# Attention with a feed-forward layer: row maxima ten units ahead instead of twelve, their rows in three transfers, side tasks in other units

## The diff under test

The lead goes from 12 to 10 units, so that before batch 0 there are 5 pairs of maxima (40 tiles) instead of 6 (48), and in the last batch units 4 and 5 take maxima too. `max1` goes from unit 4 to 6, `max0` from 12 to 14, `proj` from 6 to 5 and `v` from 14 to 15. The two transposes of maxima stand in the middle of their unit, as the other tasks do, and no longer at its end. VectorE's three steps after them move accordingly, and before batch 0 the transpose comes after the first two tiles of the fifth pair instead of after all eight. The three parts leave by three transfers of two rows each, not by six of one row.

```diff
-LEAD = 12
+LEAD = 10
...
-    AT = {"norm1": 2, "outT": 3, "max1": 4, "proj": 6, "q": 7, "k": 9, "norm0": 10, "max0": 12, "v": 14}
+    AT = {"norm1": 2, "outT": 3, "proj": 5, "max1": 6, "q": 7, "k": 9, "norm0": 10, "max0": 14, "v": 15}
...
-        late = TASK.get(u, "").startswith("max")
-        RING += [("exp", n), ("exp", n + 1)] + ([] if late else task) + [("exp", n + 2), ("exp", n + 3)] + (task if late else [])
+        RING += [("exp", n), ("exp", n + 1)] + task + [("exp", n + 2), ("exp", n + 3)]
...
-            for parity in range(2):
-                for n in range(PARTS):
-                    row = RG * parity + TAIL + n
-                    sp.dma_start(q_tail[c][row:row + 1, half * HP:(half + 1) * HP, :],
-                                 max_part[half][HP * ST * parity:HP * ST * (parity + 1), n, :]).then_inc(mrow_in[half], 16)
+            for n in range(PARTS):
+                row = TAIL + n
+                sp.dma_start(q_tail[c][row:row + RG + 1:RG, half * HP:(half + 1) * HP, :],
+                             max_part[half][:, n, :]).then_inc(mrow_in[half], 16)
...
-                pe.wait_ge(mrow_in[u // (UNITS // 2)], 96 * b + 96)
+                pe.wait_ge(mrow_in[u // (UNITS // 2)], 48 * b + 48)
...
             for t in range(ST):
                 for slot in range(2):
                     score_max(0, 0, pair, t, slot)
-            if pair == HP:
-                pe.wait_ge(misc_rd, PRO - 1)
-                t_max(0, 0, spare_bank)
+                if pair == HP and t == 0:
+                    pe.wait_ge(misc_rd, PRO - 1)
+                    t_max(0, 0, spare_bank)
...
                 chunk(b, c, u, 0, ahead)
-                if task and not task.startswith("max"):
+                if task:
                     side_task(b, c, u, task)
                 chunk(b, c, u, 1, ahead)
-                if task.startswith("max"):
-                    side_task(b, c, u, task)
...
         for pair in range(LEAD // 2):
             for n in range(2 * ST):
                 maximum(0, pair, n // 2, n % 2)
-            if pair == HP:
-                max_rest1(0, 0, spare_bank)
-                max_part2(0, 0, PRO - 1)
-                max_part3(0, 0)
+                if pair == HP and n == 2:
+                    max_rest1(0, 0, spare_bank)
+                elif pair == HP and n == 3:
+                    max_part2(0, 0, PRO - 1)
+                elif pair == HP and n == 4:
+                    max_part3(0, 0)
...
-                    if before.startswith("max") and t < 2:
-                        mb, half = (b + 1, 0) if before == "max0" else (b, 1)
-                        if t == 0:
-                            max_part2(mb, half, tasks_before(b, u - 1))
-                        else:
-                            max_part3(mb, half)
+                    if task.startswith("max") and t == 2:
+                        max_rest1(*maxima_of(b, task), task_bank(b, u))
+                    elif task.startswith("max") and t == 3:
+                        max_part2(*maxima_of(b, task), count)
+                    if before.startswith("max") and t == 0:
+                        max_part3(*maxima_of(b, before))
...
-                    if u >= UNITS - 2:
-                        first_norm(u - DRAIN + 2)
-                if task == "max0":
-                    max_rest1(b + 1, 0, task_bank(b, u))
-                elif task == "max1":
-                    max_rest1(b, 1, task_bank(b, u))
+                    if u >= UNITS - (DRAIN - 2):
+                        first_norm(u - 2)
```

More of the change, by code:

```diff
@@ L572, in e_max @@
             if b >= 1:
-                act.wait_ge(mrow_in[half], 96 * b)
+                act.wait_ge(mrow_in[half], 48 * b)
             nc.scalar.copy(max_part[half][:, 0, :], bank[0:HALF * ST, 0:P]).then_inc(mpart1, 1)
@@ L628, in body @@
                 exps(b, u, (0, 1))
-                if task and not task.startswith("max"):
+                if task:
                     side_copy(b, c, u, task)
                 exps(b, u, (2, 3))
-                if task.startswith("max"):
-                    side_copy(b, c, u, task)
                 if u == HALF:
@@ L687, in normalise, with maxima_of @@
             last.then_inc(misc_rd, 1)
+        def maxima_of(b, task):
+            return (b + 1, 0) if task == "max0" else (b, 1)
         def stats(b, t):
```

## The computation

```python
x = layernorm(x + attention(x, w_qkv, w_out))      # x: 16 batches x 512 tokens x 128, 16 heads of 8
x = layernorm(x + mixture_of_experts(x))           # 8 experts, top 2

def attention(x, w_qkv, w_out):
    q, k, v = split_heads(x @ w_qkv)
    p = softmax(q @ k.T / sqrt(8))                 # per head 512 x 512
    return merge_heads(p @ v) @ w_out
```

## Where the time went without the edit

| | |
|---|---|
| median of 3 runs | 1010.51 us (1009.93 to 1013.52) |
| the profiled execution | 1012.04 us |
| its span | 1010.2 us |
| TensorE busy | 959.9 us, 95% |
| VectorE busy | 871.4 us, 86% |
| ScalarE busy | 708.7 us, 70% |
| GpSimd busy | 254.2 us, 25% |

### One profiled run, no edit

How to read it: one execution, slowest core, us unless ns; L and a number is a source line. 1 busy time by engine, 2 the same in 40 slices (tenths; PEclk the granted TensorE clock), 3 DMA queues, 4 the chain that set the end, 5 groups by cost and what they waited for, 6 DMA issues and landing times. The chain is left out here.

```text
span 1010.2 us, 18752 instructions
## 1 busy us (share of the span) xinstructions
PE 959.9 (95%) x6840; PEld 364.7 (36%) x6840; DVE 871.4 (86%) x1899; ACT 708.7 (70%) x1398; POOL 254.2 (25%) x277
## 2 busy tenths in 40 slices
PE   3799999999999999999999999999999889999993
PEld 1122333232333323232323333332322256678673
DVE  4789999999998999999999989999998478917697
ACT  2037878878887888787888878788878675344455
POOL 4102031312213030313122230303011000076376
PEclk9999999999999999999999999999999999999997
DMA  4933535354554635353645545353401070411475
GB/s 138 228 74 116 117 117 120 125 125 145 115 147 106 160 120 117 116 118 117 136 133 110 155 115 151 118 127 116 107 25 32 1 212 2 178 50 38 142 218 162
DMA packets 104700, 119.99 MB, mean 119 GB/s; under 512 B 14240, under 2 KB 85280, under 8 KB 104608
## 3 DMA queue, kind: packets, MB, share of 16 engines
q1 hardware_dynamic: 102048, 111.89, 40.9%
q0 software_dynamic: 2560, 6.90, 2.7%
HBM read 61.86 MB, written 56.10 MB: 117 GB/s over the span
## 5 line engine op out<-in xcount | busy, mean ns | idle before, releaser
L654 DVE TENSOR_REDUCE neg_max<-max_ps 128x1 f32<-128x512 f32 x1024 | 650.3, 679 | 64.3 <-PE max_ps L418 58.1
L543 ACT ACTIVATE probs<-ring_ps 128x512 f32<-128x512 f32 x1024 | 540.6, 601 | 143.1 <-PE ring_ps L436 142.9
L418 PE MATMUL max_ps<-k_main,q_main 64*128 64x512 bf16 x1024 | 379.8, 394 | 7.5 <-DMA k_tail<-qk_rows 6.3
L436 PE MATMUL ring_ps<-q_tail,k_tail 64*128 64x512 bf16 x1024 | 318.5, 379 | 0.8 <-DMA q_tail<-max_part 0.8
L426 PE MATMUL ring_ps<-q_main,k_main 64*128 64x512 bf16 x1024 | 309.3, 382 | 1.7 <-ACT probs L543 1.2
L447 PE MATMUL pv_ps<-probs,v_ones 128*32 128x512 f32 x2048 | 273.1, 605 | 0.8 <-ACT probs L543 0.8
L426 PEld LDWEIGHTS ring_ps<-q_main,k_main 64*128 64x128 bf16 x1024 | 70.1, 94 | 271.1 <-ACT probs L543 224.2
L418 PEld LDWEIGHTS max_ps<-k_main,q_main 64*128 64x128 bf16 x1024 | 95.8, 94 | 129.5 <-DVE neg_max L654 80.5
L436 PEld LDWEIGHTS ring_ps<-q_tail,k_tail 64*128 64x128 bf16 x1024 | 95.2, 95 | 17.4 <-DMA q_tail<-max_part 1.6
L329 POOL TENSOR_TENSOR z_stage<-z,attn_out 128x512 f32<-128x512 f32 x15 | 19.4, 1296 | 296.7 <-issue 274.3
L447 PEld LDWEIGHTS pv_ps<-probs,v_ones 128*32 128x32 f32 x2048 | 40.3, 108 | 80.1 <-ACT probs L543 49.8
(11 more groups left out here) (177 smaller groups left out, 821.9 us busy)
## 6 DMA issues: line engine op xcount, KB each, us to landing
qk_rows<-part SPq DMA_DIRECT2D x96, 384.0 KB, 3.3
q_main<-qk_rows SPq DMA_DIRECT2D x64, 256.0 KB
k_main<-qk_rows SPq DMA_DIRECT2D x64, 256.0 KB
sum_rows<-zero_row SPq DMA_DIRECT2D x16, 512.0 KB, 3.4
x1T<-sum_rows SPq DMA_DIRECT2D x32, 256.0 KB, 3.4
x_rows<-z SPq DMA_DIRECT2D x16, 272.0 KB, 3.4
xT<-in_xT POOLq DMA_DIRECT2D x16, 256.0 KB, 5.3
z<-in_L_attn_x SPq DMA_DIRECT2D x16, 256.0 KB, 8.3
```

The lines of the kernel that those rows point to most:

```text
L418: nc.tensor.matmul(max_ps[:, n % BANKS, :], q_main[c][rows, pair, t * P:(t + 1) * P], k_main[c][rows, pair, :], start=True, stop=True).the ...
L436: nc.tensor.matmul(exp_bank(b, n), k_tail[c][rows_of(j % 2), 2 * g + j // 2, t * P:(t + 1) * P], q_tail[c][rows_of(j % 2), 2 * g + j // 2, ...
L543: nc.scalar.activation(probs[u % 2][:, j, :], exp_bank(b, n), ACT.Exp, scale=SCALE).then_inc(exp_done, 1)
L654: nc.vector.tensor_reduce(neg_max[pair // HP][:, parity_of(slot), pair % HP, t:t + 1], max_ps[:, n % BANKS, :], AX.X, ALU.max, negate=True ...
```

## Timing with the edit

Change in run time: +1.7%.

The changed kernel takes 1029.62 us (median of 4, 1027.23 to 1030.04), the kernel before 1011.07: a ratio of 1.0173, 95% interval 1.0154 to 1.0192. The change costs 18.6 us.

A forecast was written before the change was run, and what follows sets the result against it. The prediction took TensorE and VectorE, both nearly full in attention, as the bound. From 1010.5 us it took 4 for the early start and added 13 for waits, giving 1019.5; it predicted 1019 us, between 1006 and 1030.

The forecast's parts named there:

- The chain from the unit of `max1` to its use: Attention, units 6 to 8: last part near 4.3 us, rows near 7.3, tail product ready near 6.7, wait 0.6 us.
- The wait for `max0`: Attention, unit 0's first tail product: TensorE waits about 0.9 us, as VectorE comes in behind after three units without a task.
- Over 31 waits that is some 23 us, of which I give back 10: Attention: 31 waits for rows cost some 23 us, less 10 absorbed by VectorE's lag and filled banks, leaving 13.
- nothing there has slack and a wait counts nearly in full: Attention: TensorE and VectorE are both nearly full, so a new wait of TensorE counts nearly in full.
- The sum: Whole kernel: 1010.5 - 4 + 13 = 1019.5 us.
- the new unit as 2.85 us: Attention, unit 6: taken as 2.85 us, which is 2.50 and a transpose.
- The gain ahead of batch 0: Ahead of batch 0: transfers start some 2 us sooner, issue takes 1.9 us less, first tail product about 4 us earlier.
- Units 4 and 5 of the last batch: Last batch: these units get eight reductions back while VectorE is idle there, costing under 0.5 us.
- The rival that the rows land in time: Attention: earlier VectorE steps or faster two-row transfers leave only the early gain, 1006.5 us; no separate chance given.

## Afterwards

### Why the direction was right and the size too small

The main cause of the 18.6 us: with a lead of 10 units the rows of the maxima land after TensorE wants them, in every half batch. With the rows sent to a tile that nobody reads and the wait gone, and all else as in the changed kernel, it took 1011.2 us and not 1029.6; these waits are 18.4 us of it, 3.1 of them ahead of batch 0. In a common batch the first tail product that needs a half's rows is held 0.58 or 0.44 us. What is left of the change without the waits nearly cancels, in the traces up to the end of attention: 6.7 us are won by starting earlier, 4.5 are lost in batches 1 to 14, where the unit with the transposes in its middle is 0.15 us longer, and 1.0 in the last batch.

Point by point:

- **The chain from the unit of `max1` to its use** was forecast as 4.3 us to the last part, 3.0 for issue and landing, 6.7 to the tail product, a wait of 0.6. The trace has 4.19, 3.03, 6.67 and 0.58. A page of the Trainium skill, "DMA: Bandwidth & Descriptors", section "Anatomy of one DMA — SWDGE (gpsimd) path", puts about 2 us of fixed cost on each DMA issued by GpSimd, nearly whatever its size; in this trace, with transfers issued by SyncE, it is some 1.8 us from the third issue to the tail product.
- **The wait for `max0`** was forecast as 0.9, because VectorE would come in behind after three plain units. It didn't: its last part was ready 4.26 us into unit 14, as for the other half, and unit 0 grew by 0.35 us.
- **"Over 31 waits that is some 23 us, of which I give back 10"**: the first failed step. The forecast itself had said that nothing there has slack and a wait counts nearly in full, and then took two fifths off. Little was given back: a gap of 0.58 lengthened unit 8 by 0.47, and in unit 0 a gap of 0.43 cost 0.35, a fifth and not two fifths. The waits inside the body came to 15.0 us and not 13, so that this term came near by luck: `max0`'s wait was sized twice too high, the part given back was too large, and batches 0 and 14 cost 2.1 and 1.5 us where a common batch costs 0.83.
- **The sum had no term for the transposes in mid-unit**: the second failed step, and the larger one. The forecast took the new unit as 2.85 us (it is 2.88), but used that only for the chain and never set it against the old unit, which is 2.73. With that move alone, the kernel before went from 46.50 to 46.83 us per batch and grew by 5.2 us. That the order of the bank ring is what lengthens the unit fits the traces, but in a common batch it was not tried alone.
- **The gain ahead of batch 0**, forecast as 4 us, is 3.3 at the first tail product and 3.6 at the first product with v: the transfers start 1.5 us earlier and not 2, and their issue and landing take 1.75 us less.
- **Units 4 and 5 of the last batch**, which take maxima again, were forecast as under 0.5 us, and units 4 to 6 there grew by 1.0. The tasks moved among these units too, and the two parts were not separated.

Put together against the kernel before: the first product with v comes 3.6 us earlier, the waits inside the body cost 15.0 and the rest of attention 5.4, so 16.8 us, and attention ends 16.8 us later in the trace. The profiled executions differ by 15.2 us in span, because behind attention the clock of the one of before fell to 0.50 for some 7 us and that of the changed kernel did not, which is worth some 1.6 us. The timed executions differ by 18.6 us, as the changed kernel's three others have spans of 1027.7 to 1028.2 us and the profiled one 1025.4, and as the profiled one of before took 1012.04 us against its median of 1011.07. Where these 2.3 to 2.8 us sit can't be seen; unit 0 of batch 1 shows that a landing can be over a microsecond late, but that this is it, is open.

The rival that the rows land in time is out: their first tail product waits in all 16 batches, in both halves. The two-row transfers are what keeps the loss small. With six one-row transfers put back, the changed kernel took 1148.4 us.

### What to carry to other kernels

Before a producer is moved closer to its consumer, add up the new chain from its own records, issue by issue, and subtract it from the consumer's time at the shortest batch, not at the mean one; where the remainder is negative, charge nearly all of it, once for each use, and look whether a gap of that length has lowered the clock. When a unit's length is estimated for such a chain, set it against the old unit's length in the same breath, as the difference is a term of the sum. Fewer and larger transfers are the part of this change worth having: with the old lead they cost nothing and the first wait went away.

### What the runs showed of the hardware

- A transfer of two rows took less to issue than one of one row: median 501 ns in the changed kernel against 589 with the six transfers put back.
- With the six transfers put back, TensorE had 31 gaps of 2.3 to 4.4 us inside the body, with dense work before them. After 29 of them it ran some 3 us or more at a granted clock of 0.50; after two, of 2.33 and 2.30 us, the clock stayed at 1.00, so the length of the gap alone does not tell. In the changed kernel it stayed at 1.00 after gaps of 0.42, 1.08 and 1.59 us. A half's rows cost 2.2 us more of waiting with the six transfers, and some 1.4 more mostly by the clock. The Trainium skill, "TensorE: Matmul & The Clock Gate", section "What's actually happening", says that a gate sets TensorE's clock by how busy it has been of late; the trace agrees with that.
- Just behind attention, where all six kernels run the same work, TensorE has idle time between short pieces of work (in the kernel before it was busy for 2.45 us of the 5 from 800 us on). In four of the six traces the granted clock then fell to 0.50 for some 7 us, and the rest of the span took 207.1 to 207.4 us from the first transpose on; in the other two, the changed kernel and the one before with only the three transfers, it stayed at 1.00 and the rest took 205.6 and 205.7.
